# Picking two of 26 rows per turn out of on-chip memory in the first update walk of a graph kernel

## The chip, the cores and the metric

The kernel runs on one core of one Trainium2 chip. The metric is the device time of one execution in microseconds (us), less is better. The core has five engines that run side by side: TensorE (PE in the profile; its weight loads are PEld), VectorE (DVE), ScalarE (ACT), GpSimd (POOL) and SyncE (SP), which here only issues transfers.

## The reference, cut to what matters

The input is a graph of 3125 nodes with 256 features each and 53125 edges, sorted by destination. Two layers follow each other. The part that matters here is the graph branch of the second layer, three rounds of "maximum over the neighbours, then a dense layer":

```python
h1 = relu(z @ Wp1.T + bp1)
p1 = _pool_max(h1, edge_src, edge_dst)
x  = relu(concat([z, p1]) @ Wm1.T + bm1)
p2 = _pool_max(x, edge_src, edge_dst)       # then Wm2, a norm; p3, Wm3, a norm
```

Beside it a linear attention runs over the same rows z: keys and values of all nodes are summed into a small map (`kv`, `k_sum`), queries are multiplied by the map, divided by a normalizer, and projected by `wo`, `bo`. Keys and queries go through elu(x) + 1.

## The kernel before, in words

**Walks.** `_pool_max` is a walk over the edges. The 53152 edge places are cut into 128 lanes of 416 consecutive edges; a step handles one edge of every lane. At each step GpSimd gathers 128 rows of 256 floats from a table in device memory by an indirect DMA (L802), into one of 13 ring places, and VectorE joins them with the running maximum (L835, `scalar_tensor_tensor`). SyncE stores the running rows to device memory, two stores per 13 steps (L878). A turn has 26 steps; a walk has 16 turns. A gather for step n may be issued once about step n - 11 has been joined, so GpSimd can run some 11 steps ahead of VectorE.

**Work beside a walk.** Other dense work is put beside the walk. A `Work` object has, for every engine, the instructions of one group of five 128-row tiles (`turn`), and for VectorE `piece(n)`, small operations placed behind step n. All engines run in order, so a VectorE piece that waits for TensorE holds up the steps behind it.

The first update walk (`walk1`) has: five key turns (`KeyValue1`, one turn per group: at step 2, 7, 12, 17, 22 VectorE takes a key-value product out of a bank; at 5, 10, 15, 20, 25 it finishes a key), one turn between, in which VectorE copies the map, and five mixed groups of two turns each (`Mixed1`). A mixed group computes queries (VectorE at steps 2 to 13), the own products z @ Wm1[:, :256].T + bm1 (`own_product`), the spread of queries through the map (VectorE divides into `heads` at 24, 27, 30, 33, 36), and the output products (VectorE adds to `c.x` at 39, 42, 45, 48, 51). The group's rows of z arrive as columns in one buffer `mix_cols` (L1074). Its load is issued by SyncE behind the last store of the previous group, because both are in one queue.

**Picks.** In the second and third update walks (`walk2`, `walk3`) three of the 26 steps are not gathered. TensorE picks these rows out of on-chip memory: `RowPicks` keeps the whole table in three 16-bit parts (`parts`), and a pick is 75 products, 25 tiles times three parts, of a one-hot matrix with the parts (L682). For each pick VectorE makes a diagonal of the source numbers (L654, four steps ahead of the pick's step), TensorE spreads it over the partitions (L667), and VectorE compares it with the node numbers to make the one-hot matrix (L659, three steps behind the pick's step, for the next use). Picks are made in one go, between the flip and the product of `Own`. The parts of a table are made by `SplitRows`: ScalarE casts, VectorE subtracts, ScalarE casts, VectorE subtracts, for five groups; for walks 2 and 3 this is done in the update stage ahead of the walk.

**Biases.** The own and output products add their bias by one more product of a row of ones with the bias row in 32-bit (L2436, L2563). In `finish_layer0` a `SplitBias` does it with three 16-bit parts in one pass (L2047).

Of the kernel before, what the change touches and what calls it, by code (L numbers as in the profile page):

```python
# [27 lines left out]
P = 128  # L28
# [3 lines left out]
G = 5  # L32
# [307 lines left out]
PICK_STEPS = (8, 17, 25)  # L340
PICK_BANKS = (0, 1, 6)
# [347 lines left out]
class SplitRows:  # L689
# [4 lines left out]
    def __init__(self, c, sb, name, rows, parts):  # L694
        self.rows, self.parts = rows, parts
        self.left = sb(f"{name}_left", [P, 2, J, D])
        self.high_ready, self.left_ready, self.mid_ready, self.low_ready = c.sems(
            name, "high_ready", "left_ready", "mid_ready", "low_ready")
# [17 lines left out]

    def low(self, vec, g):
# [5 lines left out]
def edge_walk(c, name, table, reduce, work=None, parts=None):  # L723
# [16 lines left out]
    with ExitStack() as own:  # L740
# [16 lines left out]
        if parts is not None:  # L757
            picks = RowPicks(c, sb, name, parts, PICK_STEPS, [c.bank[b][:, 0:D] for b in PICK_BANKS],
                             c.bank[7][:, 0:P])
# [9 lines left out]
        def slots(engine, which, group, between):  # L769
# [4 lines left out]
            for n, w in enumerate(work):  # L774
                w.before(engine, which)
                if n == 1:
                    between(turn, w)
                    turn += 1
# [36 lines left out]
        def _(vec):  # L815
# [30 lines left out]
            stage(0, 1)  # L846
            vec.memset(state[:, RING - 1, :], 0.0).then_inc(walked, 1)  # L847
# [42 lines left out]
        def _(pe):  # L890
            def group(i, g, w):
# [3 lines left out]
                for r in range(w.TURNS):  # L895
                    for s in range(picks.K):
                        j, odd = divmod(r * picks.K + s, 2)
                        own = odd == 0 and j < J
                        if own:
                            w.flip(pe, g, j)  # L900
                        picks.pick(pe, i + r, s, walked, CREDIT)
                        if own:
                            w.multiply(pe, g, j)
# [6 lines left out]
            if picks:  # L910
                picks.open(pe)
            slots(pe, "tensor", group, between)
# [11 lines left out]
        def _(act):  # L924
            slots(act, "scalar", lambda i, g, w: w.turn(act, "scalar", g), lambda i, w: None)
# [1124 lines left out]
def finish_layer0(c, r):  # L2050
# [6 lines left out]
    with own:  # L2057
# [8 lines left out]
        h = sb("h", [P, NT, D])  # L2066
# [150 lines left out]
class KeyValue1(Work):  # L2217
# [47 lines left out]
    def turn(self, eng, which, g):  # L2265
# [3 lines left out]
        if which == "tensor":  # L2269
            self.cols.wait(eng, g, 0)  # L2270
# [9 lines left out]
            for j in range(J):  # L2280
                if j + 1 < J:
                    product(j + 1)
                eng.wait_ge(self.key_ready, g * J + (j + 1))
# [60 lines left out]
class Mixed1(Work):  # L2344
# [8 lines left out]
    def buffers(self, sb):  # L2353
        c = self.c
        self.wx = sb("w_x", [P, KD, D])
        self.bx = sb("b_x", [1, D])
# [4 lines left out]
        self.bo = sb("b_o", [1, D])  # L2361
# [9 lines left out]
            "heads_ready", "flipped", "heads_t_ready", "product", "added", "step")  # L2371

    def first(self, eng, which):
        c, d = self.c, self.c.dram
        if which == "sync":
            eng.dma_start(self.wq[:, :, :], chunked(d["L1_mix_wq"])).then_inc(self.w_in, 16)
            eng.dma_start(self.wo[:, :, :], chunked(d["L1_mix_wo"])).then_inc(self.w_in, 16)
            eng.dma_start(self.bo[:, :], one_row(d["L1_mix_bo"])).then_inc(self.w_in, 16)
            eng.dma_start(self.wx[:, :, :], chunked(d["w_m1_t"])[:, 0:KD, :]).then_inc(self.w_in, 16)
            eng.dma_start(self.bx[:, :], one_row(d["L1_gnn_bm1"])).then_inc(self.w_in, 16)  # L2380
# [3 lines left out]
    def before(self, eng, which):  # L2384
        eng.wait_ge(self.w_in, 6 * 16)
        if which == "tensor":
            eng.wait_ge(self.kv.map_ready, 1)
# [12 lines left out]
    def turn(self, eng, which, g):  # L2400
# [4 lines left out]
        if which == "tensor":  # L2405
            kv.cols.wait(eng, g, G)
            for n, (m, half) in enumerate(parts):
# [5 lines left out]
                last.then_inc(self.query, 1)  # L2413
            for j in range(J):
                eng.wait_ge(self.own_ready, g * J + (j + 1))
                own_product(eng, c, c.bank[2][:, 0:D], [kv.cols.buf[:, k, j * P:j * P + P] for k in range(KD)],
                            self.wx, self.bx).then_inc(self.own_product, 1)
            eng.wait_ge(self.q_ready, g * 4 + 6)
# [516 lines left out]
```

## Time and profile before

| | us |
|---|---|
| median of three runs | 3043.27 |
| range of the runs | 3042.71 to 3046.76 |
| the profiled execution, its own time | 3047.57 |
| its span, first to last instruction | 3045.8 |
| first update walk, first to last gather | 531.3 |
| second and third update walk, first to last gather | 467.9 and 471.8 |

Times in the rows count from the start of the span. Busy time is the time in which an engine executes something. The granted clock is the share of 2.4 GHz that TensorE ran at: 1.00 is 2.4 GHz and 0.50 is 1.2 GHz, the only two levels. A 32-bit product shows as two records in a row (x2), so two products over the 256 inputs are four records.

### The profile page before, as it was taken

How to read it: one execution, taken by the hardware profiler on the slowest of the kernel's cores; microseconds unless marked ns; L12 is line 12 of the kernel's file. 1: busy time of each engine (PE TensorE's matmuls, PEld its weight loads, DVE VectorE, ACT ScalarE, POOL GpSimd, SP SyncE). 2: the span in 40 equal slices, each digit the busy share in tenths (PEclk: the TensorE clock that was granted, in tenths of full speed). 3: DMA queues.
4: the chain of work that ended last, by engine and by line, in shares of the span. 5: the costliest groups of instructions: out<-in, count | busy, mean ns of one | idle time of the engine just before them, and what ended most of it. 6: DMA issues, size and time to landing. Idle time of an engine off the chain costs nothing. (4 is left out here: it accounts for less than half of the span.)

```text
span 3045.8 us, 46148 instructions
## 1 busy us (share of the span) xinstructions
PE 2212.3 (73%) x13671; PEld 1722.4 (57%) x13671; DVE 1834.3 (60%) x3916; ACT 526.6 (17%) x1371; POOL 1879.4 (62%) x1945
## 2 busy tenths in 40 slices
PE   5547777557995544267666899999659999977484
PEld 3224455346995322134334788888448888866374
DVE  4546666463123645455554888878588888857534
ACT  3002111132223612011013000000220000005121
POOL 1777777633552067777774777777547777762374
PEclk8776888757998677565557999999879999987687
DMA  6666666625435266666664566666436666652246
GB/s 213 213 226 216 222 210 213 192 89 165 155 117 175 95 205 224 216 216 221 211 215 143 193 228 215 225 214 221 129 123 224 225 215 214 223 183 75 84 131 203
DMA packets 225372, 569.33 MB, mean 187 GB/s; under 512 B 52070, under 2 KB 118278, under 8 KB 225286
## 3 DMA queue, kind: packets, MB, share of 16 engines
q0 software_dynamic: 91968, 251.26, 28.5%
q1 hardware_dynamic: 130038, 313.78, 28.3%
q10 hardware_dynamic: 3280, 3.28, 0.3%
q8 instruction: 37, 0.61, 0.1%
q14 instruction: 49, 0.40, 0.0%
HBM read 304.01 MB, written 264.15 MB: 187 GB/s over the span
## 5 line engine op out<-in xcount | busy, mean ns | idle before, releaser
L835 DVE SCALAR_TENSOR_TENSOR walk_state<-walk_state,walk_mark,walk_ring 128x256 f32<-128x256 f32 x1568 | 758.4, 484 | 434.7 <-DMA walk_ring<-support,walk_idx 148.5
L802 POOL DMA_INDIRECT walk_ring<-a,walk_idx x736 | 718.0, 976 | 225.6 <-issue 150.2
L682 PE MATMUL bank<-graph_parts,walk_pick_hot 128*128 128x256 bf16 x7200 | 805.6, 273 | 0.0
L682 PEld LDWEIGHTS bank<-graph_parts,walk_pick_hot 128*128 128x128 bf16 x7200 | 702.1, 98 | 96.2 <-issue 7.6
L802 POOL DMA_INDIRECT walk_ring<-h,walk_idx x416 | 404.6, 973 | 245.7 <-DVE walk_state L847 118.0
L802 POOL DMA_INDIRECT walk_ring<-support,walk_idx x416 | 406.5, 977 | 187.1 <-issue 96.6
L659 DVE TENSOR_TENSOR walk_pick_hot<-bank,walk_node 128x3200 bf16<-128x3200 f32 x100 | 348.4, 3484 | 2.9 <-PE bank L667 2.9
L2009 DVE TENSOR_TENSOR experts_result<-bank,experts_down_b 128x256 f32<-128x256 f32 x120 | 51.0, 425 | 285.8 <-PE bank L1956 285.8
L1936 PE MATMUL bank<-experts_cols,experts_up_w 128*128 128x128 f32 x1472 | 193.7, 284 | 24.2 <-SPq L1896 14.6
L1936 PEld LDWEIGHTS bank<-experts_cols,experts_up_w 128*128 128x128 f32 x1472 | 182.2, 200 | 26.4 <-issue 23.7
L1956 PE MATMUL bank<-experts_down_w,experts_hidden 128*128 128x256 f32 x736 | 183.2, 387 | 0.0
L1974 ACT ACTIVATE experts_hidden<-bank,experts_up_b 128x128 f32<-128x128 f32 x368 | 108.0, 366 | 293.8 <-PE bank L1936 292.3
L1956 PEld LDWEIGHTS bank<-experts_down_w,experts_hidden 128*128 128x128 f32 x736 | 134.6, 196 | 14.2 <-issue 0.5
L1874 POOL DMA_INDIRECT expert_out<-experts_result,routes_write_idx x64 | 63.1, 986 | 110.7 <-DVE experts_result L2009 107.5
L1429 PE MATMUL bank<-walk_w_fc,walk_hidden 128*128 128x256 f32 x300 | 88.3, 454 | 39.5 <-DVE x_acc L1392 38.9
L2611 PE MATMUL bank<-update_w,update_fetched_cols 128*128 128x256 f32 x300 | 91.3, 438 | 23.4 <-ACT update_fetched_cols L2603 22.8
L2556 ACT COPY graph_own<-bank 128x256 f32 x50 | 18.6, 372 | 490.1 <-PE bank L2563 490.1
L1864 POOL DMA_INDIRECT experts_rows<-z,routes_read_idx x64 | 61.9, 968 | 62.7 <-POOLq L109 43.5
L1470 POOL DMA_INDIRECT update_fetched<-state,end_idx x75 | 79.8, 1064 | 31.6 <-issue 18.6
L1429 PEld LDWEIGHTS bank<-walk_w_fc,walk_hidden 128*128 128x128 f32 x300 | 66.2, 228 | 58.5 <-DVE x_acc L1392 40.9
L667 PE MATMUL bank<-walk_pick_diag,ones 128*128 128x128 f32 x204 | 43.6, 297 | 66.3 <-DVE walk_pick_diag L654 51.6
L1864 POOL DMA_INDIRECT experts_rows<-z,graph_read_idx x56 | 54.1, 967 | 55.1 <-POOLq L109 38.3
(405 smaller groups left out, 2964.2 us busy)
## 6 DMA issues: line engine op xcount, KB each, us to landing
state<-walk_state SPq DMA_DIRECT2D x128, 896.0 KB
state<-walk_state SPq DMA_DIRECT2D x128, 768.0 KB
walk_mix_cols<-z_cols SPq DMA_DIRECT2D x20, 640.0 KB, 6.7
walk_ring<-a,walk_idx POOLq DMA_INDIRECT x736
experts_up_w<-in_L_ffn_w SPq DMA_DIRECT2D x18, 512.0 KB, 7.6
experts_down_w<-in_L_ffn_w SPq DMA_DIRECT2D x18, 512.0 KB, 5.7
walk_ring<-support,walk_idx POOLq DMA_INDIRECT x416
walk_ring<-h,walk_idx POOLq DMA_INDIRECT x416
```

The lines of the kernel that those rows point to most:

```text
L659: vec.tensor_tensor(self.hot[:, s, :, :], self.spread_to.unsqueeze(1).to_broadcast([P, NT, P]), self.node[:, :].unsqueeze(2).to_broadcast( ...
L682: last = pe.matmul(self.picked_bank(s), self.hot[:, s, t, :], self.parts[:, t, part, :], start=(t == 0 and part == 0), stop=(t == NT - 1 a ...
L802: pool.indirect_dma_start(ring[:, j, :], None, table[:, :], bass.IndirectOffsetOnAxis(idx[:, h, j:j + 1], 0)).then_inc(arrived[j], 16)
L835: vec.scalar_tensor_tensor(out=state[:, j, :], in0=state[:, (j - 1) % RING, :], scalar=mark[:, h, j:j + 1], in1=row, op0=join, op1=merge). ...
L1429: eng.matmul(bank, self.u[:, f, j * P:j * P + P], self.w2[:, f, :], start=(f == 0), stop=False)
L1470: pool.indirect_dma_start(fetched[:, t % SLOT, :], None, c.dram["state"][:, :], bass.IndirectOffsetOnAxis(c.end_idx[:, t:t + 1], 0)).then_ ...
L1864: pool.indirect_dma_start(rows[:, q, :], None, table[:, :], bass.IndirectOffsetOnAxis(r.read_idx[:, n:n + 1], 0)).then_inc(arrived[q], 16)
L1874: pool.indirect_dma_start(out[:, :], bass.IndirectOffsetOnAxis(r.write_idx[:, n:n + 1], 0), result[:, n % B, :], None).then_inc(sent[n % B ...
L1936: last = pe.matmul(c.bank[2 + b][:, f * P:f * P + P], up_w[:, s, k, f * P:f * P + P], cols[:, b, k, :], start=(k == 0), stop=(k == KD - 1))
L1956: last = pe.matmul(c.bank[4 + b][:, 0:D], hidden[:, b, f, :], down_w[:, s, f, :], start=(f == 0), stop=(f == KF - 1))
L1974: last = act.activation(hidden[:, b, f, :], c.bank[2 + b][:, f * P:f * P + P], act_func, bias=up_b[:, s, f:f + 1])
L2611: last = pe.matmul(self.bank(t), self.cols[:, t % 4, k, :], self.w[:, k, :], start=(k == 0), stop=(k == KD - 1))
```

## The change

`walk1` gets picks, two of 26 steps (12 and 25), in banks 5 and 6. Its table, the rows h, stays on the chip: `finish_layer0` writes it into `layer.rows`, and at the head of the walk `SplitRows` makes the parts (`all_scalar`, `all_vector`), ahead of the release of the first gathers, with the walk's own state buffer as scratch. The picks are cut into pieces that stand at named places of TensorE's order in `KeyValue1` and `Mixed1`; in the turn between they run whole. The own and output products of all three walks take a `SplitBias`. Banks of the mixed group are moved (spread to 0 and 1, flips to 3 only, output to 4). The own products are kept in `layer.rows` during `walk1`, and in a buffer of their own afterwards.

```diff
+THREE_PICKS = ((8, 17, 25), (0, 1, 6))
+TWO_PICKS = ((12, 25), (5, 6))
 # edge_walk, VectorE
             stage(0, 0)
             stage(0, 1)
+            if split:
+                split.all_vector(vec)
             vec.memset(state[:, RING - 1, :], 0.0).then_inc(walked, 1)
 # edge_walk, TensorE
+            if split:
+                pe.wait_ge(split.low_ready, G)
             slots(pe, "tensor", group, between)
 # KeyValue1
+    def picking_turn(self, eng, g, pick):
+        def aside(j):
+            if j == -1:
+                pick(0, 0, 0, 13)
+            if j == 1:
+                pick(0, 0, 13, NT)
+            if j >= 2:
+                pick(0, 1, *((0, 9), (9, 17), (17, NT))[j - 2])
 # Mixed1: place in TensorE's order -> (turn, pick, first tile, end)
+        pieces = {
+            "top": ((0, 0, 0, 17),), "query 3": ((0, 0, 17, NT),),
+            "own 1": ((0, 1, 0, 6),), "own 3": ((0, 1, 6, 12),), "spread 1": ((0, 1, 12, NT),),
+            "spread 4": ((1, 0, 0, 12),), "out 0": ((1, 0, 12, NT),),
+            "out 1": ((1, 1, 0, 9),), "out 2": ((1, 1, 9, 17),), "out 3": ((1, 1, 17, NT),),
+        }
 # Mixed1.before, VectorE
+            self.bx.split(eng)
+            self.bo.split(eng)
 # Own.first, VectorE (walks 2 and 3)
+            self.bias.split(eng)
-    return pe.matmul(bank, c.ones[0:1, :], b[:, :], start=False, stop=True)
+    return bias.add(pe, bank)
 # program
-            edge_walk(c, "walk1", d["h"], "max0", (kv, Mixed1(c, kv, layer)))
+                edge_walk(c, "walk1", d["h"], "max0", (kv, Mixed1(c, kv, layer)), parts=parts, pattern=TWO_PICKS,
+                          split_rows=layer.rows)
```

## Rows read from the trace of the kernel before

**Rows 1.** Windows, walks 1 and 2: us; PE, PEld, DVE, ACT, POOL busy; clock, DMA, GB/s.
```profile
1078.82:1610.16 531.34, 300.93 (x725) 162.94 (x726) 275.88 (x729) 65.55 (x194) 403.69 (x416) 0.62 0.66 218
1677.16:2145.04 467.88, 451.21 (x3870) 389.95 (x3871) 375.68 (x571) 26.20 (x74) 356.09 (x368) 0.99 0.65 216
```

**Rows 2.** Waits of POOL in walk1: us in total, times, longest.
```profile
POOL walk_ring L802 <- DVE walk_state L835: 32.0, 101, 1.5
```

**Rows 3.** Timeline of ACT and DVE at the end of update1: a split.
```profile
1669.31 1.25 ACT L704 CAST graph_parts<-graph_rows 128x1280 bf16<-128x1280 f32 x1
...
1670.85 1.48 DVE L710 TENSOR_TENSOR update_update_left<-graph_rows,graph_parts 128x1280 f32<-128x1280 f32 x1
```

**Rows 4.** Timeline of walk1's head: first gather; last steps of key turn one.
```profile
1078.82 0.99 POOL L802 DMA_INDIRECT walk_ring<-h,walk_idx  x1 [118.05 <-DVE walk_state L847]
...
1115.62 1.01 DVE L835 SCALAR_TENSOR_TENSOR walk_state<-walk_state,walk_mark,walk_ring 128x256 f32<-128x256 f32 x2 [1.92 <-DMA walk_ring<-h,walk_idx]
```

**Rows 5.** Timeline of PE in walk2: a pick and a bias.
```profile
2091.44 8.35 PE L682 MATMUL bank<-graph_parts,walk_pick_hot 128*128 128x256 bf16 x75
...
2100.81 0.69 PE L2563 MATMUL bank<-walk_b_x,ones 1*128 1x256 f32 x2
```

**Rows 6.** Timeline of DVE in walk2: a compare, steps, a diagonal, a step 12 and the next.
```profile
2094.03 3.48 DVE L659 TENSOR_TENSOR walk_pick_hot<-bank,walk_node 128x3200 bf16<-128x3200 f32 x1
2097.43 1.00 DVE L835 SCALAR_TENSOR_TENSOR walk_state<-walk_state,walk_mark,walk_ring 128x256 f32<-128x256 f32 x2
2098.34 0.43 DVE L654 TENSOR_SCALAR walk_pick_diag<-ident,walk_pick_src 128x128 f32<-128x128 f32 x1
2098.53 1.52 DVE L835 SCALAR_TENSOR_TENSOR walk_state<-walk_state,walk_mark,walk_ring 128x256 f32<-128x256 f32 x3
...
2108.87 0.48 DVE L835 SCALAR_TENSOR_TENSOR walk_state<-walk_state,walk_mark,walk_ring 128x256 f32<-128x256 f32 x1
...
2110.02 0.48 DVE L835 SCALAR_TENSOR_TENSOR walk_state<-walk_state,walk_mark,walk_ring 128x256 f32<-128x256 f32 x1 [0.22 <-DVE walk_idx L819]
```

**Rows 7.** Timeline of PE in finish_layer0: a bias by the 16-bit pass.
```profile
1057.08 0.28 PE L2047 MATMUL bank<-finish_finish_b_parts,finish_finish_b_ones 3*128 3x256 bf16 x1
```

**Rows 8.** Timeline of a mixed group in walk1: own product, one tile's heads.
```profile
1369.38 2.07 PE L2562 MATMUL bank<-walk_w_x,walk_mix_cols 128*128 128x256 f32 x4 [1.57 <-ACT graph_own L2447]
...
1390.49 0.16 DVE L2474 TENSOR_SCALAR walk_inv<-bank 128x8 f32<-128x8 f32 x1
...
1391.33 1.58 DVE L835 SCALAR_TENSOR_TENSOR walk_state<-walk_state,walk_mark,walk_ring 128x256 f32<-128x256 f32 x3
```

**Rows 9.** Timeline of all engines where a mixed group begins (steps 49 to 51 first).
```profile
1347.45 1.52 DVE L835 SCALAR_TENSOR_TENSOR walk_state<-walk_state,walk_mark,walk_ring 128x256 f32<-128x256 f32 x3
...
1350.02 0.58 SPq L1074 DMA_DIRECT2D walk_mix_cols<-z_cols  x1
...
1357.94 6.00 PE L2410 MATMUL bank<-walk_mix_cols,walk_w_q 128*128 128x320 f32 x12 [7.07 <-DMA walk_mix_cols<-z_cols]
...
1360.48 0.55 DVE L2460 TENSOR_SCALAR walk_q_low<-bank,walk_b_q 128x320 f32<-128x320 f32 x1 [6.46 <-PE bank L2410]
...
1364.97 1.34 PE L2410 MATMUL bank<-walk_mix_cols,walk_w_q 128*128 128x320 f32 x4 [1.02 <-DVE walk_q L2468]
```

**Rows 10.** Columns' buffer in walk1: its ten loads from issue to landing.
```profile
DMA to landing us min/median/max: 6.2/6.8/8.8
```

**Rows 11.** Timeline of SP: issues of the column loads of walk1.
```profile
1217.36 0.58 SPq L1074 DMA_DIRECT2D walk_mix_cols<-z_cols  x1
...
1282.76 0.57 SPq L1074 DMA_DIRECT2D walk_mix_cols<-z_cols  x1
...
1415.82 0.58 SPq L1074 DMA_DIRECT2D walk_mix_cols<-z_cols  x1
```

**Rows 12.** Timeline of a key turn: first product taken, first sums.
```profile
1129.10 0.69 DVE L2311 TENSOR_TENSOR walk_kv_raw<-bank,walk_b_kv 128x512 f32<-128x512 f32 x1 [9.42 <-PE bank L2275]
...
1131.80 0.71 PE L2286 MATMUL bank<-walk_value,walk_key 128*128 128x129 f32 x4 [0.37 <-DVE walk_key L2321]
```

More of the change, by code:

```diff
@@ L715, in mid, with all_scalar, all_vector @@
         act.copy(self.part(g, 1), self.left[:, g % 2, :, :]).then_inc(self.mid_ready, 1)
+    def all_scalar(self, act):
+        for g in range(G + 1):
+            if g < G:
+                self.high(act, g)
+            if g > 0:
+                self.mid(act, g - 1)
+    def all_vector(self, vec):
+        for g in range(G + 1):
+            if g < G:
+                self.rest(vec, g)
+            if g > 0:
+                self.low(vec, g - 1)
+        vec.wait_ge(self.low_ready, G)
     def low(self, vec, g):
@@ L757, in edge_walk @@
         if parts is not None:
-            picks = RowPicks(c, sb, name, parts, PICK_STEPS, [c.bank[b][:, 0:D] for b in PICK_BANKS],
-                             c.bank[7][:, 0:P])
+            steps, banks = pattern
+            picks = RowPicks(c, sb, name, parts, steps, [c.bank[b][:, 0:D] for b in banks], c.bank[7][:, 0:P])
+        split = None
+        if split_rows is not None:
+            split = SplitRows(c, name, split_rows, parts,
+                              state[:, 0:2 * J, :].rearrange("p (a j) d -> p a j d", a=2))
         gathered = [n for n in range(TURN) if not picks or picks.slot(n) is None]
@@ L774, in slots @@
             for n, w in enumerate(work):
+                if n == 1 and which == "tensor":
+                    between(turn, w)
                 w.before(engine, which)
-                if n == 1:
+                if n == 1 and which != "tensor":
                     between(turn, w)
-                    turn += 1
+                turn += n == 1
                 with engine.Fori(0, G - 1 if w.LAST_DIFFERS else G) as g:
@@ L894, in group @@
                     return
[L895 to L903, printed above, removed]
+                w.picking_turn(pe, g, lambda r, s, first=0, end=NT: picks.pick(pe, i + r, s, walked, CREDIT, first, end))
             def between(i, w):
@@ L2398, in between, with picking_turn, aside, turn @@
         self.kv.between(eng, n)
-    def turn(self, eng, which, g):
+    def picking_turn(self, eng, g, pick):
+        pieces = {
[4 more added lines that the diff above has]
+        }
+        def aside(place):
+            for piece in pieces.get(place, ()):
+                pick(*piece)
+        self.turn(eng, "tensor", g, aside)
+    def turn(self, eng, which, g, aside=lambda place: None):
         c, kv = self.c, self.kv
@@ L2543, in multiply, with picking_turn @@
         eng.wait_ge(self.ready, g * J + (j + 1 + J - reuse(j, 2)))
-        own_product(eng, c, c.bank[4 + j % 2][:, 0:D], [self.cols[:, j % 2, k, :] for k in range(KD)],
-                    self.w, self.b).then_inc(self.product, 1)
+        own_product(eng, c.bank[4 + j % 2][:, 0:D], [self.cols[:, j % 2, k, :] for k in range(KD)],
+                    self.w, self.bias).then_inc(self.product, 1)
+    def picking_turn(self, eng, g, pick):
+        for u in range(9):
+            j, odd = divmod(u, 2)
+            if not odd:
+                self.flip(eng, g, j)
+            pick(*divmod(u, 3))
+            if not odd:
+                self.multiply(eng, g, j)
     def turn(self, eng, which, g):
@@ L2570, in __init__ @@
         self.rows = sb("rows", [P, NT, D])
-        self.own = sb("own", [P, NT, D])
+        self.own = self.rows
 class Multiply:
@@ L2643, in update @@
         if parts is not None:
-            split = SplitRows(c, sb, name, layer.rows, parts)
+            split = SplitRows(c, name, layer.rows, parts, sb("left", [P, 2, J, D]))
         TURNS_AFTER = 4 if last else (2 if ln else 1)
@@ L2872, in program @@
                     ACT.Relu)
-            finish_layer0(c, r)
+            finish_layer0(c, r, layer.rows)
         own, sb = stage(c, "graph1")
@@ L2889, in program @@
                     Own(c, "own3", layer, d["w_m3_t"], d["L1_gnn_bm3"], offset=d["L1_gnn_ln3_b"]),),
[L2890 to L2892 removed]
+                          parts=parts, pattern=THREE_PICKS)
+                update(c, "update3", layer, d["w_m3_t"], ln=(d["L1_gnn_ln3_g"], d["L1_gnn_ln3_b"]),
+                       out_rows=d["z4"], last=r)
             route(c, r, "route1", True)
```

76 lines of the change are left out of this document (44 added, 32 removed).

## The prediction, written before the changed kernel was run

> **What bounds the kernel now.** I read the page first, then the windows of the update walks, then who waited for whom in them, then the timelines. In the windows [rows 1] the fifth pair of figures is GpSimd's: 404 us busy of 531 in the first walk, whose mean granted clock is 0.62, and 356 of 468 in the second at a clock of 0.99. The first walk makes 416 gathers in 531.34 us, one per 1.28 us; the second 368 in 467.88, one per 1.27. So with three picks per turn the gathers come at the same pace as with none: GpSimd issues them without a pause. Its waits in the first walk [rows 2] are 0.3 us each, and 1.5 at most: no other engine holds it up by more than that. The first walk is bound by GpSimd, and a gather that is not made is worth 1.28 us for as long as GpSimd stays the one that everybody waits for.
>
> **What the change removes.** Two gathers per turn, 32 in all: 32 x 1.28 = 41 us.
>
> **What it adds ahead of the walk.** The split stands before the release of the first gather. One cast, then ten subtractions in a row on VectorE, since ScalarE's casts fit beside them: 1.25 + 10 x 1.48 [rows 3] = 16.0 us, between 14.5 (the ten spaced closer, as pipelined operations overlap) and 17.3 (one more operation of ScalarE's length ahead of it). Nothing hides it: VectorE, ScalarE and GpSimd have nothing else to do there. What was late before, the weights and columns of the first product, arrives under it; I give the first key turn the same length behind its first gather as before, 1116.6 - 1078.8 = 37.8 us [rows 4].
>
> **What becomes of a turn.** A pick must be done before VectorE's step 12 and step 25, so each stretch from pick to pick has a shortest length, given by what TensorE must do in its order and what it must wait for. GpSimd's pace would be 24 x 1.28 = 30.7 us a turn, 15.4 a stretch. The 11 steps that GpSimd runs ahead absorb a late stretch once, not every turn. Prices at full clock: a tile of a pick 8.35 / 25 = 0.33 us [rows 5]; a step 0.5, a compare 3.4 to the next step, the refill behind steps 12 and 25 0.65 [rows 6]; a bias 0.28 in place of 0.69 [rows 5, 7]; an own or output product 1.2 with it, being half of 2.07 at half clock and a bias, and one tile's heads 0.84 [rows 8]; two query products 1.07 (x12 in 6.00 and x4 in 1.34 bound four records to 1.3 to 2.0, and 1.34 has some 0.3 of its pipeline in it) [rows 9], so two key-value products of 512 columns instead of 320 are 1.7.
>
> A mixed group, from step 51 to step 51:
> - 51 to 12: the load is behind the last store. The last step ended at 1348.97 and the first query product began at 1357.94 [rows 9], 9.0 later; that load took 7.9 from issue, the median one 6.8 [rows 10], so I take 8.0. Queries 1.4; from VectorE taking the first to the last query product 4.5 (1360.48 to 1364.97); that product 1.1; 8 tiles 2.6; end and step 0.75. Sum 18.4. The 17 tiles at "top" (5.6) are hidden by the load.
> - 12 to 25: five own products 6.0; two waits of 0.75 for ScalarE's copy that no piece fills (1.57 at half clock, [rows 8]); spreads 0.9; 25 tiles 8.3; ends 0.7. Sum 17.4.
> - 25 to 38: the piece at "spread 4" stands behind a product that needs the heads of step 30. VectorE comes there after refill 0.65, five steps 2.5, compare 3.4, two heads 1.7: 8.2. TensorE is idle for most of that. Then spread 0.4, 12 tiles 4.0, flip and copy 1.1, output product 1.2, 13 tiles 4.3, end and step 0.75. Sum 19.9.
> - 38 to 51: VectorE to step 42 with a compare and its two adds 6.9 (the third output waits for it), two outputs 2.4, a flip and copy 1.1, 16 tiles 5.3, end and step 0.75. Sum 16.4.
>
> Together 72.1 us, against 61.4 at GpSimd's pace, and against 66.5 before, (1415.82 - 1282.76) / 2 by the loads of three groups [rows 11]. So a group gets slower by 5.6, five groups by 28.
>
> A key turn: 25 to 12 is load 8.0, first product 2.0, from taking it to the first sums 2.7 (1129.10 to 1131.80, [rows 12]), sums 0.45, a product 1.7, 12 tiles 4.0, end and step 0.75: 19.6. 12 to 25 is VectorE's raw copy, refill, three steps, compare and key 6.7, sums 0.45, a product 1.7, 16 tiles 5.3 with sums 0.45 between, end 0.75: 15.4. Together 35.0, against (1216.3 - 1116.6) / 3 = 33.2 before, from the end of turn one to the load that follows turn four [rows 4, 11]: three turns 5 us. The fifth and the turn between, where VectorE makes two bias splits and copies the map while TensorE has only picks, come to about 66 against 65.4: 1.
>
> **What queues behind the new waits.** Behind VectorE's wait for a pick stand the following steps, whose ring places GpSimd wants back and whose stores SyncE sends; SyncE's next load of columns is behind them too. Behind TensorE's wait for a diagonal (made four steps ahead of the pick, spread right after a pick's last piece) stand the spread products or the next output. All of that is inside the stretches as I added them, since each starts from the pick's own step.
>
> **TensorE's clock.** The sum so far is at full clock. The first walk's mean was 0.62 [rows 1], an own product after a wait of 1.57 ran at half clock [rows 8], and twelve records of queries behind 7 us without work took 6.00, 2.0 per four, where four later ones take 1.34 [rows 9]. The dense picks of the second walk keep it at 0.99 [rows 1]. A mixed group still leaves TensorE idle for most of 8 us (25 to 30) and some 2 for the load. Bounds: nothing, if the picks keep the clock up; 15 us a group, if queries, own products and the pieces between them go at half clock for most of their time. I take 4 a group, two stretches of 2 us at double length, as the picks are nearest to those of the second walk: 20 us.
>
> **Walks 2 and 3.** The bias pass saves TensorE 50 x 0.4 us, but GpSimd paces them: nothing. VectorE's bias split (eight small operations, some 3 us at the 0.43 of a diagonal, [rows 6]) delays its first steps behind gathers that already run ahead: 0 to 1 us each. I take 0; without that cover it would be 3 each. The bias loads, a row broadcast to three, are issued with the weights long before use; the moved order on SyncE's queue lies under the split. Moved banks, `layer.rows` in place of two buffers and the longer life of the parts issue nothing new.
>
> **A lock between VectorE and GpSimd.** The second walk has 48 diagonals, 0.43 us or less each [rows 6], and keeps the first walk's gap per gather [rows 1]; so I charge GpSimd nothing for the 32 diagonals here. If each held it up for its length, 32 x 0.3 to 0.43, some 9 to 14 of the 41 us would be lost; where GpSimd paces, the time would be near 3027 rather than 3018. I give that 0.02, inside the first rival. The Trainium skill states such a rule (SBUF — State Buffer, section "SBUF: two separate sides"): VectorE copies and scalings that use both memory ports keep GpSimd from writing the descriptors of its gathers. By that rule the diagonals would be such operations; the trace of the second walk does not agree.
>
> **Sum.** 16 + 5 + 1 + 28 = +50 at full clock, +20 for the clock: +70. Against the profiled execution's own 3047.57 that is 3117.6; the median of the runs lies 4.3 lower, so 3113.
>
> **Rivals.**
> - *GpSimd keeps the pace* (faster). If every stretch stays under 15.4 us, the 41 come whole: 41 - 16 = 25 less, 3018. The second walk, with more picks per turn, speaks for it. Against it: there each slot's one-hot matrix is made a turn ahead and nothing stands between the picks; here stretch 25 to 38 alone is 19.9. It decides below a group of 64: at 63 the five groups would give back 17 and the walk come out even with the split. Chance 0.14.
> - *Half clock in most of the mixed groups.* 15 us a group more than my full-clock sum: 50 + 75 = +125, 3168. The idle stretches that went with half clock before speak for it, the dense picks against. Chance 0.15.
> - *The stretches overlap better than I add them* (pieces done earlier by what the ring holds, loads at their fastest, the clock up): a group of 67 to 69, +25 to +35, 3073. Chance 0.12.
> - *Gain and split cancel*, a group of 63 to 64: within 0.2% of before. Chance 0.04.
> - My own case has 0.55, with a range of its own of 3085 to 3160.
>
> **How the numbers follow.** A difference of 0.2%, 6 us, is about what a measurement of this kernel can tell from no change. Faster 0.14, same 0.04, slower 0.82. The range 3052 to 3170 leaves out the first and the fourth rival, and the far end of the second.
>
> **What would show it.** In the changed profile: the first gather of the first walk some 16 us later behind the stage's start; gaps of GpSimd well over 0.3 us there, put down to VectorE's steps; VectorE waiting for picks at steps 12, 25 and 38; column loads 70 to 76 us apart in the mixed groups and 35 in the key turns; TensorE idle behind step 25 of each group's first turn; walks 2 and 3 unchanged within 2 us. I am wrong if the loads come 62 us apart (GpSimd still paces), if the split hides, or if the clock stays at 1.00 with a walk that is still slower than 560 us, when some other wait is longer than I added.

## The result, and the profile after

| | us |
|---|---|
| before, median of four runs beside the changed kernel | 3043.98 |
| changed, median of four runs (3099.45 to 3106.27) | 3104.20 |
| ratio, with its 95% interval | 1.0194 (1.0177 to 1.0212) |
| changed, the profiled execution's own time and its span | 3099.45 and 3097.7 |

The change makes the kernel 60 us slower by the medians. The two profiled executions lie only 52 apart (spans 3097.7 and 3045.8), since the one of before was a long one of its kernel and this one the shortest of its own. The reading below is of these 52; where the rest comes from is told with the repeat of the changed kernel.

The windows of the changed kernel answer to [rows 1]: the first walk from first to last gather, four mixed groups out of it, and the second walk (columns: us, then busy time and count of PE, PEld, DVE, ACT and POOL, granted clock, DMA share, GB/s).

```profile
1095.05:1647.17 552.12, 441.31 (x3031) 335.69 (x3032) 385.86 (x796) 64.70 (x190) 373.85 (x383) 0.95 0.59 197
1304.92:1594.94 290.02, 229.28 (x1598) 178.19 (x1596) 193.33 (x401) 29.04 (x72) 191.55 (x199) 0.95 0.58 193
1727.94:2197.00 469.06, 444.92 (x3839) 386.42 (x3840) 378.40 (x578) 26.20 (x74) 355.24 (x367) 0.97 0.64 216
```

The first walk makes 32 gathers fewer and takes 21 us more. One gather per 1.44 us is slower than GpSimd's pace of 1.28, while the clock rose from 0.62 to 0.95. GpSimd's waits in that walk (total, times, longest; compare [rows 2]) say who holds it up now:

```profile
POOL walk_ring L822 <- DVE walk_state L855: 92.1, 100, 5.2
POOL walk_ring L822 <- issue: 82.3, 270, 0.3
POOL walk_ring L822 <- DVE walk_state L869: 16.7, 1, 16.7
```

32.0 us behind VectorE's steps became 92.1, with single waits of 5.2 where 1.5 was the longest. A hundred waits of 0.3 would be 30 us, as before; the other 60 were not there. The one wait of 16.7 is the split, ahead of the first gather: in a later run, with the split moved behind the first gathers, it is 1.0, so the split holds GpSimd up for 15.7.

The timelines of GpSimd and of SyncE give the marks that answer to [rows 4, 11]: the first gather, then the column loads of the second and fifth key turn, of the first, the second and the last mixed group.

```profile
1095.05 0.99 POOL L822 DMA_INDIRECT walk_ring<-h,walk_idx  x1 [16.74 <-DVE walk_state L869]
...
1134.96 0.65 SPq L1092 DMA_DIRECT2D walk_mix_cols<-z_cols  x1
...
1238.53 0.58 SPq L1092 DMA_DIRECT2D walk_mix_cols<-z_cols  x1
...
1304.92 0.57 SPq L1092 DMA_DIRECT2D walk_mix_cols<-z_cols  x1
...
1379.62 0.57 SPq L1092 DMA_DIRECT2D walk_mix_cols<-z_cols  x1
...
1594.94 0.57 SPq L1092 DMA_DIRECT2D walk_mix_cols<-z_cols  x1
```

With the same marks of before, the 52 us divide so: first gather 16.2 later (1095.05 against 1078.82); first key turn 0.8; three key turns 4.1 (103.6 against 99.5); the fifth and the turn between 1.0 (66.4 against 65.4); four mixed groups 24.1 (290.0 against 265.9); the fifth group and the stage behind it 4.5; walks 2 and 3, from the first gather to the last step, 1.5 and 1.6; the rest 2.0 less.

Inside a mixed group, VectorE's steps that take a pick (step 51, then 12, 25, 38 and 51 of the next group; in brackets its idle time before) mark the four stretches:

```profile
1378.10 0.48 DVE L855 SCALAR_TENSOR_TENSOR walk_state<-walk_state,walk_mark,bank 128x256 f32<-128x256 f32 x1 [1.37 <-PE bank L682]
...
1395.59 0.48 DVE L855 SCALAR_TENSOR_TENSOR walk_state<-walk_state,walk_mark,bank 128x256 f32<-128x256 f32 x1 [0.72 <-PE bank L682]
...
1412.46 0.48 DVE L855 SCALAR_TENSOR_TENSOR walk_state<-walk_state,walk_mark,bank 128x256 f32<-128x256 f32 x1 [3.87 <-PE bank L682]
...
1433.85 0.48 DVE L855 SCALAR_TENSOR_TENSOR walk_state<-walk_state,walk_mark,bank 128x256 f32<-128x256 f32 x1 [7.81 <-PE bank L682]
...
1449.95 0.48 DVE L855 SCALAR_TENSOR_TENSOR walk_state<-walk_state,walk_mark,bank 128x256 f32<-128x256 f32 x1 [1.37 <-PE bank L682]
```

The stretches take 17.5, 16.9, 21.4 and 16.1 us, each more than GpSimd's 15.4, and VectorE waits for TensorE at the end of every one. The longest is 25 to 38. TensorE's timeline there, with VectorE's compare, shows why:

```profile
1415.55 0.72 PE L2480 MATMUL bank<-walk_map,walk_q 128*128 128x132 f32 x4 [2.54 <-DVE walk_heads L2537]
...
1415.80 3.48 DVE L659 TENSOR_TENSOR walk_pick_hot<-bank,walk_node 128x3200 bf16<-128x3200 f32 x1
...
1421.09 1.25 PE L2480 MATMUL bank<-walk_map,walk_q 128*128 128x132 f32 x4 [4.83 <-DVE walk_heads L2537]
1422.13 5.21 PE L682 MATMUL bank<-graph_parts,walk_pick_hot 128*128 128x256 bf16 x36
```

The products of "spread 3" and "spread 4" wait 2.54 and 4.83 for heads that VectorE makes behind the pick and behind the compare. Behind them stand the first twelve tiles of the next pick, whose one-hot matrix has been ready since step 15. And the clock is lower behind the idle time: the spread product takes 1.25 against 0.72, and the 36 pick products 5.21 where 36 x 0.111 = 4.0 is full clock.

At the other end, the 17 tiles at "top" just fill the load that is behind step 51 (issued at 1379.62). So it is in four of the five groups; in the first one TensorE still waits 3.6 us for the columns, and the group takes 74.7. The second group:

```profile
1380.15 5.74 PE L682 MATMUL bank<-graph_parts,walk_pick_hot 128*128 128x256 bf16 x51
1385.72 1.51 PE L2464 MATMUL bank<-walk_mix_cols,walk_w_q 128*128 128x320 f32 x5
```

TensorE's waits in the four mixed groups, summed (total, times, longest):

```profile
PE bank L2480 <- DVE walk_heads L2537: 29.7, 8, 5.0
PE bank L2464 <- DVE walk_q L2526: 8.2, 8, 1.1
PE bank L2492 <- ACT walk_heads_t L2508: 7.4, 16, 0.5
PE bank L2492 <- DVE x_acc L2545: 7.2, 4, 1.8
PE bank L2634 <- ACT rows L2505: 4.4, 8, 0.6
PE bank L2464 <- DMA walk_mix_cols<-z_cols: 3.6, 1, 3.6
```

That is 60 us, 15 a group, half of them for heads. A group has 57 us of work for TensorE and 61.4 at GpSimd's pace; with 15 us of waits it takes 72. So the theory to test was: the picks' work fits, and it is only the order of the pieces that does not. The rival was that VectorE's two compares a turn (7 us) make the stretches too short whatever TensorE does.

### The profile page after: what moved, and what is told of

It reads as the page before. It is cut to its first block and busy times, and to the rows that moved or that the text cites. A ratio compares the mean times of both kernels' runs of the same rounds, so it can differ in the third digit from the quotient of the medians.

```text
span 3097.7 us, 51153 instructions
## 1 busy us (share of the span) xinstructions
PE 2353.5 (76%) x16038; PEld 1901.0 (61%) x16039; DVE 1973.9 (64%) x4028; ACT 539.1 (17%) x1381; POOL 1849.2 (60%) x1914
## 5 line engine op out<-in xcount | busy, mean ns | idle before, releaser
L682 PE MATMUL bank<-graph_parts,walk_pick_hot 128*128 128x256 bf16 x9600 | 1096.3, 275 | 0.2
L682 PEld LDWEIGHTS bank<-graph_parts,walk_pick_hot 128*128 128x128 bf16 x9600 | 942.5, 99 | 136.5 <-issue 11.1
L855 DVE SCALAR_TENSOR_TENSOR walk_state<-walk_state,walk_mark,walk_ring 128x256 f32<-128x256 f32 x1536 | 742.7, 484 | 310.6 <-DMA walk_ring<-support,walk_idx 157.0
L822 POOL DMA_INDIRECT walk_ring<-h,walk_idx x384 | 374.8, 976 | 195.0 <-DVE walk_state L855 92.1
L659 DVE TENSOR_TENSOR walk_pick_hot<-bank,walk_node 128x3200 bf16<-128x3200 f32 x133 | 463.4, 3484 | 3.6 <-PE bank L667 3.6
L855 DVE SCALAR_TENSOR_TENSOR walk_state<-walk_state,walk_mark,bank 128x256 f32<-128x256 f32 x128 | 61.5, 481 | 138.7 <-PE bank L682 135.8
L667 PE MATMUL bank<-walk_pick_diag,ones 128*128 128x128 f32 x272 | 58.3, 298 | 107.8 <-DVE walk_pick_diag L654 89.3
L667 PEld LDWEIGHTS bank<-walk_pick_diag,ones 128*128 128x128 f32 x272 | 42.9, 199 | 117.1 <-DVE walk_pick_diag L654 96.1
```

Source lines behind the costliest of these rows:

```text
L659: vec.tensor_tensor(self.hot[:, s, :, :], self.spread_to.unsqueeze(1).to_broadcast([P, NT, P]), self.node[:, :].unsqueeze(2).to_broadcast( ...
L667: pe.matmul(self.spread_to, self.c.ones[:, :], self.diag[:, s, :], start=True, stop=True).then_inc(self.spread, 1)
L682: last = pe.matmul(self.picked_bank(s), self.hot[:, s, t, :], self.parts[:, t, part, :], start=(t == 0 and part == 0), stop=(t == NT - 1 a ...
L822: pool.indirect_dma_start(ring[:, j, :], None, table[:, :], bass.IndirectOffsetOnAxis(idx[:, h, j:j + 1], 0)).then_inc(arrived[j], 16)
L855: vec.scalar_tensor_tensor(out=state[:, j, :], in0=state[:, (j - 1) % RING, :], scalar=mark[:, h, j:j + 1], in1=row, op0=join, op1=merge). ...
```

## The experiments

Each run differs from the changed kernel as its diff shows; times are medians, ratios are to the kernel before on the same chip.

**The bias pass alone.** Picks and split taken out of the first walk.

```diff
 # edge_walk
-        if parts is not None:
+        if pattern is not None:
             steps, banks = pattern
 # program
-                edge_walk(c, "walk1", d["h"], "max0", (kv, Mixed1(c, kv, layer)), parts=parts, pattern=TWO_PICKS,
-                          split_rows=layer.rows)
+                edge_walk(c, "walk1", d["h"], "max0", (kv, Mixed1(c, kv, layer)), parts=parts, pattern=None)
```

> The bias pass, the moved banks and the rows kept on the chip alone; the first walk gathers all 26 rows and makes no parts. If GpSimd paces all three walks, TensorE's 0.4 us per product are worth nothing and the time stays within 2 us of before: 3042 to 3046. Rival: VectorE's eight small operations ahead of walks 2 and 3 and in the turn between are on the path (walks 2 and 3 were 1.5 and 1.6 us longer in the changed trace): 3 to 5 us slower, 3047 to 3049.

It took 3050.70 us, ratio 1.0015 (1.0006 to 1.0024): the rival came true, with 4 us. Beside the trace of before, the first walk is unchanged within 1 us, and the first turns of walks 2 and 3, 23 gathers each, take 31.1 and 32.2 us instead of 29.2 and 30.2. In the second walk's head, first gather and VectorE's work ahead of its first step:

```profile
1677.69 0.96 POOL L822 DMA_INDIRECT walk_ring<-a,walk_idx  x1 [1.03 <-DVE walk_state L869]
...
1686.54 0.27 DVE L2053 CAST walk_own_high<-walk_own_b 3x256 bf16<-3x256 f32 x1
...
1689.42 0.17 DVE L2062 MEMSET walk_own_ones<- 3x128 bf16 x1
1689.76 1.53 DVE L855 SCALAR_TENSOR_TENSOR walk_state<-walk_state,walk_mark,walk_ring 128x256 f32<-128x256 f32 x3 [0.17 <-issue]
```

The eight operations take 3.2 us, as priced, but VectorE has two compares ahead of them, so that the first step comes 12.1 us behind the first gather. By then ten of the 13 ring places are used, and GpSimd has to wait later in the turn, once for 1.6 us.

**The bias pass in the first walk only.** As the run before, but walks 2 and 3 keep the 32-bit row.

```diff
 # Own
-        self.bias = SplitBias(self.c, sb, self.name, self.b_table, self.step)
+        self.b = sb("b_x", [1, D])
-            self.bias.split(eng)
 # the load and TensorE's waits go back likewise
-        own_product(eng, bank, cols, self.w, self.bias)
+        eng.matmul(bank, c.ones[0:1, :], self.b[:, :], start=False, stop=True)
```

> As the run of the biases alone, but walks 2 and 3 keep their 32-bit bias. If VectorE's eight small operations ahead of the first step of walks 2 and 3 are what that run lost (first turns 31.1 and 32.2 instead of 29.2 and 30.2), the first turns go back to 29.2 and 30.2 and the time to that of before, within 2 us: 3 to 4 us less than that run. Rival: something else in the moved buffers costs it: 1.0010 to 1.0020 of before again.

It took 3047.51 us, ratio 0.9995 (0.9985 to 1.0005): the loss is gone. The first turns are 29.2 and 30.1 again, and the first step stands 8.8 behind the first gather:

```profile
1675.17 0.96 POOL L822 DMA_INDIRECT walk_ring<-a,walk_idx  x1 [1.03 <-DVE walk_state L869]
...
1684.01 1.52 DVE L855 SCALAR_TENSOR_TENSOR walk_state<-walk_state,walk_mark,walk_ring 128x256 f32<-128x256 f32 x3
```

**Split and biases, no picks.** The first of these runs, with `split_rows=layer.rows` left in.

> As the run of the biases, and the parts of the table are made at the head of the first walk, but no row is picked there: 26 gathers a turn. If the split is fully exposed and each later turn goes at GpSimd's pace: 16 us over the run of the biases, first gather 16.2 us later behind the stage's start, group of two turns 66.5. Rival: the weights and columns that arrive under the split give part of it back: 8 to 12 us.

It took 3066.21 us, ratio 1.0072 (1.0059 to 1.0085): 15.5 over the run of the biases. The first gather is 15.3 later than there, the column load of the second key turn 15.9, and the start of the second walk 13.1. So the split is exposed. Nothing comes back in the first key turn, where the rival expected it; 2 to 3 us come back later, and from what is not shown.

**One piece moved.**

```diff
-            "own 1": ((0, 1, 0, 6),), "own 3": ((0, 1, 6, 12),), "spread 1": ((0, 1, 12, NT),),
-            "spread 4": ((1, 0, 0, 12),), "out 0": ((1, 0, 12, NT),),
+            "own 1": ((0, 1, 0, 6),), "own 3": ((0, 1, 6, 12),), "spread 1": ((0, 1, 12, NT), (1, 0, 0, 12)),
+            "out 0": ((1, 0, 12, NT),),
```

> One piece moved: the twelve tiles of the second turn's first pick stand behind "spread 1" instead of "spread 4", in TensorE's idle time behind step 25. If TensorE's order in each stretch sets the pace, the stretch 25 to 38 falls from 21.3 to about 16.0 (12 tiles at 0.33, and 1.3 for the nine tiles at half clock), five groups give 25 us back: 3079 to 3083. Rival: VectorE's own work (five steps, a compare, heads) or GpSimd sets it: the same time as the changed kernel, 3100 to 3106.

It took 3096.16 us, ratio 1.0167 (1.0154 to 1.0180), 8 us less than the changed kernel by the medians, 13 by the profiled executions, where some 25 had been put down. The stretch 25 to 38 fell from 21.4 to 18.4, and the others stayed: the direction of the theory, and some half of its size in that stretch. What is left there, on TensorE:

```profile
1419.22 1.25 PE L2480 MATMUL bank<-walk_map,walk_q 128*128 128x132 f32 x4 [3.71 <-DVE walk_heads L2537]
...
1421.35 2.07 PE L2492 MATMUL bank<-walk_w_o,walk_heads_t 128*128 128x256 f32 x4 [0.46 <-ACT walk_heads_t L2508]
...
1423.68 2.49 PE L682 MATMUL bank<-graph_parts,walk_pick_hot 128*128 128x256 bf16 x14
```

Four microseconds of picks were too little to fill the wait for the heads: 3.71 are left, and the output product (2.07 for the 1.13 of full clock) and 14 pick products (2.49 for 1.6) behind it run at half clock. By itself this run does not rule out the compares.

**One pick per turn, at step 25.**

```diff
-TWO_PICKS = ((12, 25), (5, 6))
+TWO_PICKS = ((25,), (6,))
 # pieces: those of the picks at step 12 left out
```

> One pick per turn, at step 25; step 12 is gathered. If the stretch between picks is what is too short, one pick leaves 32 us a turn at GpSimd's pace for work that needs some 26 to 30 us, so that GpSimd paces again: 16 of the split less 16 x 1.28 = 20.5, 4 us faster than before, 3037 to 3043, groups of 64 us. Rival: picks cost by number (VectorE's compares, the split): half of the loss of two picks behind the split, 16 + 18 = 34 us slower, 3075 to 3080.

It took 3068.99 us, ratio 1.0083 (1.0069 to 1.0097): both the case and the rival were wrong. The key turns came to GpSimd's 31.4, but the groups to 68.1, of which 32.1 from step 25 to 51 and 35.7 to 36.1 from 51 to 25. With no pick under the load, TensorE stands still there. The twelve records of queries behind it go mostly at half clock, and so does an own product:

```profile
1361.73 6.00 PE L2458 MATMUL bank<-walk_mix_cols,walk_w_q 128*128 128x320 f32 x12 [5.83 <-DMA walk_mix_cols<-z_cols]
...
1373.16 2.07 PE L2628 MATMUL bank<-walk_w_x,walk_mix_cols 128*128 128x256 f32 x4 [1.99 <-ACT rows L2499]
```

My "26 to 30 us" had left out that the load, the queries, five own products and a pick are one chain from step 51 to 25. So the pieces do not only cost: those under the load also keep the clock.

**The mixed groups' pieces placed anew.** A piece in each wait, and nearly all of the second turn's first pick behind the second and third spread. Its last tile stays behind the first output, as the last tile is followed by the spread of the next diagonal, made only at step 34, and VectorE needs the fourth spread before that.

```diff
-            "top": ((0, 0, 0, 17),), "query 3": ((0, 0, 17, NT),),
-            "own 1": ((0, 1, 0, 6),), "own 3": ((0, 1, 6, 12),), "spread 1": ((0, 1, 12, NT),),
-            "spread 4": ((1, 0, 0, 12),), "out 0": ((1, 0, 12, NT),),
-            "out 1": ((1, 1, 0, 9),), "out 2": ((1, 1, 9, 17),), "out 3": ((1, 1, 17, NT),),
+            "top": ((0, 0, 0, 17),), "query 1": ((0, 0, 17, 20),), "query 2": ((0, 0, 20, 23),),
+            "query 3": ((0, 0, 23, NT),), "own 0": ((0, 1, 0, 4),), "own 1": ((0, 1, 4, 8),),
+            "own 2": ((0, 1, 8, 12),), "own 3": ((0, 1, 12, 16),), "spread 1": ((0, 1, 16, NT), (1, 0, 0, 13)),
+            "spread 2": ((1, 0, 13, 24),), "out 0": ((1, 0, 24, NT), (1, 1, 0, 8)),
+            "flip 1": ((1, 1, 8, 10),), "out 1": ((1, 1, 10, 14),), "flip 2": ((1, 1, 14, 16),),
+            "out 2": ((1, 1, 16, 20),), "flip 3": ((1, 1, 20, 22),), "out 3": ((1, 1, 22, NT),),
 # tensor, behind the flip of each output
+                aside(f"flip {j}")
```

> The pieces of the mixed groups alone placed anew, so that each stands in a wait of TensorE: three tiles behind each query and four behind each own product, 24 of the second turn's first pick behind the second and third spread, and only its last tile behind the first output. If TensorE's order and the idle time in it set the length of a group, its idle of some 9 us (4.8 and 1.8 behind step 25 and 38, the rest behind queries, own and output products) mostly goes: groups of 63 to 66 us instead of 71.8, with GpSimd's pace at 61.4 as the floor; 30 to 40 us less than the changed kernel, 3064 to 3074. Rival: VectorE's two compares a turn are what the stretches lack: groups stay at 68 or more, as in the run with one piece moved.

It took 3047.75 us, ratio 0.9998 (0.9988 to 1.0007): 56 us less than the changed kernel by the medians and 60 by the ratios, more than the 30 to 40 that I had expected, with every compare still in place. The rival fell. Four groups in the windows, GpSimd's waits in them, and TensorE's:

```profile
1307.28:1551.23 243.95, 222.60 (x1605) 173.81 (x1603) 193.96 (x402) 28.65 (x72) 185.64 (x192) 0.99 0.68 227
```

```profile
POOL walk_ring L822 <- issue: 41.7, 137, 0.3
POOL walk_ring L822 <- DVE walk_state L855: 15.5, 51, 0.3
```

```profile
PE bank L2495 <- DVE x_acc L2548: 9.9, 8, 1.7
PE bank L2466 <- DMA walk_mix_cols<-z_cols: 6.0, 3, 3.7
PE bank L2495 <- ACT walk_heads_t L2511: 3.7, 8, 0.5
PE bank L2482 <- DVE walk_heads L2540: 0.8, 2, 0.5
```

The four groups take 244.0 us, 61.0 each, where they took 290.0: GpSimd's pace, 1.27 per gather. No wait of GpSimd is longer than 0.3, TensorE's fell from 60 us to 20, and the granted clock is 0.99. It is the same work, in another order.

**The key turns' pieces too.**

```diff
-            if j == -1:
-                pick(0, 0, 0, 13)
-            if j == 1:
-                pick(0, 0, 13, NT)
-            if j >= 2:
-                pick(0, 1, *((0, 9), (9, 17), (17, NT))[j - 2])
+            if j == -1:
+                pick(0, 0, 0, 17)
+            if j == 0:
+                pick(0, 0, 17, 24)
+            if j == 1:
+                pick(0, 0, 24, NT)
+            if j >= 1:
+                pick(0, 1, *((0, 7), (7, 13), (13, 19), (19, NT))[j - 1])
```

> As the run before it, and the key turns too: 17 tiles under the load instead of 13, seven more behind the first two products, the second pick begun one product earlier. Key turns of 31 to 32 us instead of 34.5: 8 to 12 us less than with the mixed groups alone. Rival: key turns are set by VectorE's chain from the load to the last key: no change.

It took 3028.35 us, ratio 0.9934 (0.9920 to 0.9949): 19 us less than the run before it. The loads of the key turns are 30.9 apart, as GpSimd paces, and the fifth turn with the one between takes 61.1 instead of 65.1, which I had not counted. That makes 20 us less than the kernel before. The 41 of the gathers, less 16 for the split and 4 for the bias pass, are 21: nearly all that the change removes now comes through.

**The split beside the first gathers, in the changed kernel.**

```diff
-            if split:
-                split.all_vector(vec)
             vec.memset(state[:, RING - 1, :], 0.0).then_inc(walked, 1)
 # slots, behind the first() of all work
+            if split and which == "vector":
+                split.all_vector(engine)
-                pe.wait_ge(split.low_ready, G)
 # RowPicks.pick, at the first tile of a piece and of each group of tiles
+                pe.wait_ge(self.split.low_ready, t // J + 1)
 # KeyValue1: VectorE's wait for the weights moved from first() to before()
```

> The changed kernel with one edit: the split stands behind the release of the first gathers and behind VectorE's first one-hot matrix, and each pick waits for the parts of its own tiles. If the parts are needed by the first pick, which the first step 12 needs, the first gather comes 16 us earlier but the first column load of the second key turn only 4 to 6: 4 to 6 us less than the changed kernel. Rival: the gathers that run under the split are kept as a lead: 12 to 16 us less.

It took 3097.14 us, ratio 1.0180 (1.0166 to 1.0193), against 1.0203 (1.0189 to 1.0217) for the changed kernel beside it: some 7 us by the ratios, 12 by the medians, with intervals that just overlap. The first gather comes at 1078.92, but the second key turn's load at 1132.59, 2.4 earlier than in the changed trace and less than the 4 to 6 put down: GpSimd makes its twelve gathers and then waits 4.2 us for step 0, which stands behind the split. The rival (the whole lead kept) fell. The first gather, with GpSimd's wait before it, and the load:

```profile
1078.92 0.99 POOL L828 DMA_INDIRECT walk_ring<-h,walk_idx  x1 [1.03 <-DVE walk_state L873]
...
1132.59 0.65 SPq L1094 DMA_DIRECT2D walk_mix_cols<-z_cols  x1
```

**All of it together:** both sets of pieces, the split beside the gathers, the 32-bit row in walks 2 and 3.

> The pieces of both kinds of turns placed anew, the 32-bit bias back in walks 2 and 3, and the split made behind the release of the first gathers, with each pick waiting for the parts of its own group of tiles. If the split's cost is that nothing runs beside it, 5 to 12 of its 16 us come back, with 3 to 4 of the bias: 10 to 15 us less than the run with all pieces placed anew, some 15 us from the kernel before on either side: 3035 to 3050. Rival: the first turn is as long as before behind the split, because its first pick needs the parts: the split stays at 16.

It took 3016.47 us, ratio 0.9892 (0.9876 to 0.9908): 32 us faster than the kernel before and 88 faster than the changed one, below the 3035 to 3050 put down, since the run with all pieces had already ended lower. Against that run it gains 12 by the medians and 8.2 by the profiled executions. In these, walks 2 and 3 give 6.0 back and the second walk begins 4.9 earlier, while the stages behind the walks took 2.8 more. The first walk in the windows:

```profile
1077.70:1579.21 501.51, 446.12 (x3123) 339.82 (x3124) 409.07 (x823) 77.00 (x203) 375.86 (x383) 0.97 0.66 222
```

**Picks in one go.** The cutting undone: each pick whole, at the place of its last piece.

```diff
+            "query 3": ((0, 0, 0, NT),), "spread 1": ((0, 1, 0, NT),), "out 0": ((1, 0, 0, NT),),
+            "out 3": ((1, 1, 0, NT),),
 # key turns
+            if j == 1:
+                pick(0, 0, 0, NT)
+            if j == 4:
+                pick(0, 1, 0, NT)
```

> The changed kernel with its picks in one go, each at the place of its last piece. If the cutting is what keeps TensorE at work under loads and waits, a mixed group pays the 17 tiles that were under the load (5.7), the two waits of own products that were filled (1.1), and some 4 of the 17 tiles between the outputs, and queries and own products behind an idle load go at half clock (4 or more): 84 to 90 us a group instead of 71.8; a key turn 4 to 8 more: 90 to 130 us slower than the changed kernel, 3195 to 3235. Rival: the order of whole picks costs little, as in walks 2 and 3: within 20 us of the changed kernel.

It took 3221.20 us, ratio 1.0575 (1.0560 to 1.0589), 112 us over the changed kernel beside it, within what was put down. Groups take 88 us (three of them here), and key turns 44.2, 10 more instead of 4 to 8. The load's wait is back, 9.34 in the first group and 4.2 to 4.5 in the others, with the queries behind it mostly at half clock:

```profile
1351.90:1616.66 264.76, 198.04 (x1210) 147.46 (x1211) 144.41 (x300) 21.81 (x54) 147.52 (x152) 0.82 0.48 162
```

```profile
1358.94 4.31 PE L2460 MATMUL bank<-walk_mix_cols,walk_w_q 128*128 128x320 f32 x8 [9.34 <-DMA walk_mix_cols<-z_cols]
```

**The changed kernel again.**

> The changed kernel itself, beside the kernel before on the chip that the next two share. Its terms read from the trace sum to 52 in the profiled execution, its first medians lie 60 apart: 52 to 62 us slower than before again.

It took 3108.72 us, ratio 1.0203 (1.0189 to 1.0217): 64 us slower than before by the medians, just above what I had put down. Its profiled execution (span 3109.1) is 11.4 longer than the first one. 8.4 of that lie ahead of the second walk: 4.7 in the second and third key turn (37.3 and 36.3 between loads, against 34.0 and 34.9) and 2.9 in the first mixed group (77.6 against 74.7), whose first query product waited 5.9 for its columns instead of 3.6. TensorE at the columns of these two key turns:

```profile
1143.38 6.75 PE L2306 MATMUL bank<-walk_w_kv,walk_mix_cols 128*128 128x512 f32 x8 [3.00 <-DMA walk_mix_cols<-z_cols]
...
1179.94 5.39 PE L2306 MATMUL bank<-walk_w_kv,walk_mix_cols 128*128 128x512 f32 x8 [2.23 <-DMA walk_mix_cols<-z_cols]
```

The same eight records took 3.70 and 3.69 in the first trace, behind waits of 1.45 and 2.33, at a granted clock of 1.00; here it is 0.54 and 0.68 while they run, so the lower level of the two for most or much of it. So the changed kernel's time moves with the clock behind a wait for columns. In the second key turn the wait was also longer, in the third it was not. What sets either I have not settled.

## Why the prediction was right, and where it was not

- **GpSimd's pace as what is lost.** Right: a walk that GpSimd paced is now paced by VectorE's waits for picks, and with the pieces in another order the same 24 gathers a turn go at 1.27 us each.
- **The split.** 16.0 forecast, 16.2 measured at the first gather, 15.7 by GpSimd's wait, 15.5 by the run without picks. That the first key turn would keep its length: 0.8 longer. The columns did not arrive under the split, as I had written, since their load was issued at 1100.44, behind it.
- **The stretches of a mixed group at full clock.** Forecast 18.4, 17.4, 19.9, 16.4, together 72.1; measured 17.5, 16.9, 21.4, 16.1, together 71.9. That the two sums nearly meet is partly luck: 1.7 of the measured 21.4 are the low clock, which the forecast has in another term, so at full clock the group would be some 70.2. The place where TensorE would sit idle, the spread products behind step 25, was the right one.
- **TensorE's clock: the term that was mis-sized.** 4 us a group were set for two places. At the load there was nothing in four of the five groups, because the picks at "top" fill it; behind step 25 it was 0.5 for a spread product and 1.2 for pick products, so 1.7 a group and some 9 in all instead of 20. The three other stretches together were 1.7 shorter than added, an error the same way, some 9 more in five groups.
- **Key turns.** Forecast 35.0 against 33.2, measured 34.5; the fifth and the turn between 1 forecast, 1.0 measured.
- **The bias pass in walks 2 and 3: the step that failed.** I had "0 to 1 us each" and took 0, as small work behind gathers that already run ahead. The price of 3 us was right and the cover was not there: 1.9 and 2.0 us in the first turns, 4 us (2 to 7 by the interval) in the time of the kernel with the bias pass alone. The whole walks were 1.5 and 1.6 longer in the changed trace, inside the 2 us that the prediction had allowed.
- **The sum.** +70 forecast; +52 in the profiled execution, +60 and +64 in the medians. Of the surplus of 18 in the profiled execution, some 11 us are the clock term and some 9 the other stretches of the groups; the bias and the late columns of the first group are small parts the other way. The 4.3 us that I took off for the profiled execution of before belonged to before alone: this kernel's profiled execution was 4.7 below its own median.
- **The rivals.** "GpSimd keeps the pace" did not come true for this order of pieces, and is what the other order gives; the 3018 worked out for it is within 2 us of the 3016 of the version with all edits, though by another path: there split and bias give 12 us back, which that rival had not counted. Half clock in most groups is nearer to what the run with whole picks shows (clock 0.82, 112 us).
- **A lock between VectorE and GpSimd.** Nothing was charged for the 32 diagonals, and with them the mixed groups in the new order keep 1.27 us per gather.

TensorE's gap of 4.8 to 5.0 us behind step 25 came in each group, and it went (0.8 us in four groups) with the same buffers and banks, by order alone. The Trainium skill (Perfetto Trace Analysis, section "Optimization Strategy") says that a gap which repeats through a stretch, on the engine that should be saturated, can mean too little on-chip memory for the next tile, by buffer count or tile size. This trace shows another cause, since buffers and banks stayed as they were. What it advises beside that, to find what the gap waits for and whether that can start sooner, is what these runs did.

## What to carry to other kernels

When work is moved onto an engine that runs in order, adding up its busy time is not enough: write down each stretch between two points where another engine needs the result, with the waits that stand in it, and compare the longest with the pace that is to be kept. Then put the new work into the waits (under loads, behind products that wait for another engine), so that it fills idle time and keeps the clock up, and ask of each piece what stands in front of it that it does not need. Small set-up work ahead of a loop is hidden only while the engine that runs ahead still has room; count what already uses that room.

## What the runs showed of the hardware

With the split beside the first gathers, the gathers themselves grew longer. GpSimd and VectorE in that run:

```profile
1082.74 0.94 POOL L828 DMA_INDIRECT walk_ring<-h,walk_idx  x1 [0.30 <-issue]
1083.98 2.05 POOL L828 DMA_INDIRECT walk_ring<-h,walk_idx  x1 [0.30 <-issue]
1086.34 1.10 POOL L828 DMA_INDIRECT walk_ring<-h,walk_idx  x1 [0.31 <-issue]
...
1095.16 1.29 POOL L828 DMA_INDIRECT walk_ring<-h,walk_idx  x1 [0.30 <-issue]
```

```profile
1079.83 3.49 DVE L660 TENSOR_TENSOR walk_pick_hot<-bank,walk_node 128x3200 bf16<-128x3200 f32 x1 [0.65 <-PE bank L668]
...
1083.80 2.83 DVE L712 TENSOR_TENSOR walk_state<-rows,graph_parts 128x1280 f32<-128x1280 f32 x2
```

Beside VectorE's compare, which has one input in a bank, a gather takes 0.94 to 0.96. From the moment that subtractions with both inputs in on-chip buffers follow each other, gathers take 1.09 to 1.29, and the first one 2.05, so 1.1 more. The Trainium skill (SBUF — State Buffer, section "SBUF: two separate sides") describes a port pair that VectorE and GpSimd share as an exclusive lock; VectorE takes it also for an operation with two inputs in that memory, but then only against a GpSimd operation that reads from it, and the other engine is blocked to the end. The rows agree in kind, as VectorE holds GpSimd up there; a block for a whole subtraction (1.48) would be more than the 0.15 to 0.35 that most of these gathers lost. That it is this lock was not tried by itself. Here it cost nothing, because GpSimd had to wait for step 0 anyway.
